# Gated RWKV6 block with a binarised FFN: single-precision projections and mixing, padded planes of R, split loads, attention on four array tiles

## The diff under test

Projections, rank products and mixing use single-precision operands as they are: `yh`, `yl`, `wp_h`, `wp_l`, `xph`, `xpl`, `xps`, `wmix` and their splits are gone. The first rank product of row 0 no longer folds mu0 into the weights; it uses `y0` like row 1. The mixing of two channels' worth (r with k, v with g) goes to 32-row groups of the array. R is written twice, once with the odd and once with the even heads' rows zeroed (`Rp`), and the levels read it in place; `Rx`, `Sx` and their copies are gone. The decay updates both planes. Attention of both head pairs is one step whose matmuls alternate over four quarters of the array; the token halves of the second pair come out swapped, which a permuted identity in `o_transpose` undoes. The w rank of the mixing is computed by token halves. x and the weights are loaded in more pieces, and small ones from ScalarE's queue. K, D and PT get a copy for each row. The orders on all engines are rewritten, and the matmuls that keep the array warm go from 9 before the last projection to 4 behind it.

```diff
-            def mix_rank(n, p):
-                for k in range(2):
-                    mm(dst[k], [(w[:, f, a, cols[k]], xh[:, p, a, t]) for f, t in ((0, now), (1, before))
-                                for a in range(HB) for w in (wmix_h, wmix_l)], stop=False)
-                for k, done in enumerate((xpw_psum, xp_psum)):
-                    mm(dst[k], [(wmix_h[:, f, a, cols[k]], xl[:, p, a, t]) for f, t in ((0, now), (1, before))
-                                for a in range(HB)], start=False).then_inc(done, 1)
             def rank(n, p):
-                for k, done in enumerate((xpw_psum, xp_psum)):
-                    mm(front_ps[:, k * T:(k + 1) * T],
-                       [(w[:, a, k * P:(k + 1) * P], y[:, a, :]) for a in range(HB)
-                        for w, y in ((wx0_h, y0_h), (wx0_l, y0_h), (wx0_h, y0_l))]).then_inc(done, 1)
+                mm(front_ps[:, T:2 * T], [(wx0_s[:, 0, 2 * R:], y0[:, 0, :])], stop=False)
+                for a in range(HB):
+                    for j in range(2):
+                        last = mm(front_ps[j * Q:(j + 1) * Q, 0:HT],
+                                  [(wx0_s[:, a, 0:2 * R], y0[:, a, j * HT:(j + 1) * HT])],
+                                  start=a == 0, stop=a == HB - 1)
+                last.then_inc(xpw_psum, 1)
+                mm(front_ps[:, T:2 * T], [(wx0_s[:, 1, 2 * R:], y0[:, 1, :])], start=False).then_inc(xp_psum, 1)
+            def mus_w(n, p):
+                for a in range(HB):
+                    for j in range(2):
+                        g, col = slice(j * Q, j * Q + R), j * BANK + a * HT
+                        last = mm(bank[:, col:col + HT], [(wx2_s[g, 0, a * P:(a + 1) * P], xpw[g, :])])
-            def mus(n, p, o):
-                for a in range(HB):
-                    last = mm(front_ps[:, a * T:(a + 1) * T], [(wx2_s[:, k, a * P:(a + 1) * P], xps[:, k, :])])
+            def mus(n, p, s):
+                bank, (*pair, a) = mus_bank(p, s + 1), PAIRS[s]
+                for side, k in enumerate(pair):
+                    g = slice(R * GROUP[k], R * GROUP[k] + R)
+                    last = mm(bank[:, side * T:(side + 1) * T], [(wx2_s[g, 1, a * P:(a + 1) * P], xp[g, :])])
-            def project(dst, cols, o):
-                return mm(dst, [(w[:, a, cols], y[:, o % 2, a * T:(a + 1) * T]) for a in range(HB)
-                                for w, y in ((wp_h, yh), (wp_l, yh), (wp_h, yl))])
+            def project(dst, cols, p, k):
+                return mm(dst, [(wp_s[:, a, cols], y[:, p, k, a, :]) for a in range(HB)])
             def v_proj(n, p, b):
                 for c in range(b * HC, (b + 1) * HC):
                     last = mm(proj_ps[:, (c % HC) * VD:(c % HC + 1) * VD],
-                              [(y[:, 1, a * T + c * P:a * T + (c + 1) * P], w[:, a, WV]) for a in range(HB)
-                               for y, w in ((yh, wp_h), (yh, wp_l), (yl, wp_h))])
+                              [(y[:, p, MV, a, c * P:(c + 1) * P], wp_s[:, a, WV]) for a in range(HB)])
             def level(n, p, l):
+                late = late_rows(p, l).rearrange("p h (c b) m -> p c h b m", c=NQ)
                 for i in range(NQ):
-                                  [(RK[pair, 1, i * Q:(i + 1) * Q],
-                                    Rx[pair, l % 2, i * HP * HALF:(i + 1) * HP * HALF])])
...
-            def attend(n, p, hp):
+            def attend(n, p):
                 for c in range(C):
-                    for h in range(hp * HP, hp * HP + HP):
-                        for j in range(2):
+                    for h in range(HP):
+                        for hp in range(2):
+                            for j in range(2):
+                                s, q = slice(j * Q, (j + 1) * Q), token_rows(hp, j)
+                                last = mm(back_ps[q, col:col + DV],
+                                          [(PT[s, p, (hp * C + c) * HP + h, :], vf[s, p, c, DV * head:DV * head + DV])],
+                                          start=False, stop=True)
-            def expand(n, p, l):
-                for h in range(NH):
-                    last = act.activation(dst, src, ACT.Copy)
             def r_out(n, p):
-                act.activation(rkF[:, 0, :], proj_ps[:, :], ACT.Copy).then_inc(r_ready, 1)
+                act.activation(Rp[:, p, 0, :], proj_ps[:, :], ACT.Identity, scale=even_s[:, 0:1])
+                act.activation(Rp[:, p, 1, :], proj_ps[:, :], ACT.Identity, scale=odd_s[:, 0:1]).then_inc(r_ready, 1)
-            def stack(n, p):
-                        sp.dma_start(xps[R * q:R * q + R, k, :], part[R * row:R * row + R, :])\
-                            .then_inc(xps_loaded[k], 16)
-            do(load_x, ROW0)
+            do(load_x, ROW0, 0)
+            do(load_x, ROW0, 1)
```

More of the change, by code:

```diff
@@ L183, in rwkv6_gated_ffn @@
-        w2_cols_loaded = sem("w2_cols_loaded")
+        warm_ready = sem("warm_ready")
         sign1_done = sem("sign1_done")
         sign2_done = sem("sign2_done")
-        w1_rows_loaded = sem("w1_rows_loaded")
         w2_abs_done = sem("w2_abs_done")
-        wx2_high = sem("wx2_high")
-        wx2_ready = sem("wx2_ready")
+        w2_halved = [sem(f"w2_halved{k}") for k in range(3)]
+        alpha1_sum = sem("alpha1_sum")
+        alpha1_ready = sem("alpha1_ready")
+        alpha2_sum = sem("alpha2_sum")
@@ L277, in rwkv6_gated_ffn @@
         st_ready = sem("st_ready")
-        sx_ready = [sem(f"sx_ready{b}") for b in range(2)]
         inter_psum = sem("inter_psum")
-        o_psum = [sem(f"o_psum{b}") for b in range(2)]
+        o_psum = sem("o_psum")
+        swap_ready = sem("swap_ready")
         osq_ready = [sem(f"osq_ready{b}") for b in range(2)]
@@ L295, in rwkv6_gated_ffn, with mus_bank @@
         out_tok = out.rearrange("b (c p) h -> b p c h", p=P)
+        PROJ = (("w1", 0), ("w2", 0), ("k", 0), ("r", 0), ("v0", 0), ("v1", 0), ("g0", 0), ("w1", 1), ("w2", 1),
+                ("g1", 0), ("k", 1), ("r", 1), ("v0", 1), ("v1", 1), ("g0", 1), ("g1", 1))
+        USE = {use: i for i, use in enumerate(PROJ)}
+        def mus_bank(p, s):
+            return back_ps if p == 0 and s % 2 == 0 else front_ps
         def wait(eng, s, value):
@@ L304, in blocks, with late_rows, decay_of, token_rows @@
             return ap.rearrange("p (b two m) -> p b two m", two=2, m=m)[:, :, half, :]
-        def decay_of(l, half):
+        def late_rows(p, l):
             m = 1 << l
-            return Dw[l][:, :].rearrange("p (b two) -> p b two", two=2)[:, :, half:half + 1]\
-                .to_broadcast([P, T // (2 * m), m])
+            return Rp[:, p, :, :].rearrange("p h (b two m) -> p h b two m", two=2, m=m)[:, :, :, 1, :]
+        def decay_of(p, l, half):
+            return Dw[l][:, p, :].rearrange("p (b two) -> p b two", two=2)[:, :, half:half + 1]
         ROW0, ROW1 = (1, 0), (2, 1)
+        def token_rows(hp, j):
+            return slice(Q, 2 * Q) if j != hp else slice(0, Q)
         def once(eng, s, n, value=1):
@@ L321, in do, with written, taken, add_x @@
             step(*row, *args)
[L324 to L340, removed]
+        def written(eng, use, p):
+            eng.wait_ge(proj_psum, USE[use, p] + 1)
+        def taken(eng, use, p):
+            eng.wait_ge(proj_taken, USE[use, p] + 1)
+        def add_x(eng, n, p, k):
+            step = {MW: 1, MR: 3, MK: 3, MV: 5, MG: 5}[k]
+            eng.wait_ge(yt_ready, STEPS * p + step)
+            eng.wait_ge(xnT_ready, 2 * n)
+            eng.tensor_tensor(y[:, p, k, :, :], y[:, p, k, :, :], xnT[:, p, :, 1:T + 1], ALU.add)\
+                .then_inc(y_ready[k], 1)
+        x_ps = ((ffn_ps[:, 0, :], ffn_ps[:, 1, :]), (proj_ps[:, :], hid_ps[:, :]))
         ffn_tok = ffn_ps[:, :, :].rearrange("p a t -> p (a t)").rearrange("p (c d) -> p c d", d=HID)
+        def by_block(ap):
+            return ap.rearrange("p (a t) -> p a t", a=HB)
         block = ctx.enter_context(nc.Block())
@@ L346, in _, with load_x @@
         def _(sp):
-            def load_x(n, p):
-                sp.dma_start(xt[:, p, :, :], x_tok[p]).then_inc(x_loaded[p], 16)
-            def stack(n, p):
[L354 to L360, removed]
-                        sp.dma_start(xps[R * q:R * q + R, k, :], part[R * row:R * row + R, :])\
-                            .then_inc(xps_loaded[k], 16)
+            def load_x(n, p, h):
+                half = slice(h * HC, (h + 1) * HC)
+                sp.dma_start(xt[:, p, half, :], x_tok[p][:, half, :]).then_inc(x_loaded[p][h], 16)
             def store(n, p, b):
@@ L390, in _, with load_small, x_out, x_high @@
         def _(act):
-            def x_high(n, p):
-                act.wait_ge(xnT_psum, n)
-                act.activation(xh[:, p, :, 1:T + 1], x_halves[p], ACT.Copy).then_inc(xh_ready, 1)
-            def x_out(n, p):
-                act.wait_ge(xnT_psum, n)
-                act.activation(xnT[:, p, :, 1:T + 1], x_halves[p], ACT.Copy).then_inc(xnT_ready, 1)
+            def load_small(n, p):
```

(260 more changed lines are left out.)

870 lines of the change are left out of this document (307 added, 563 removed).

## What the kernel has to compute

```python
xn = layernorm(x)                                  # x: (16, 512, 256)
delta = shift(xn) - xn                             # shift: the token before
xp = tanh((xn + delta * mu0) @ W_x0.T)             # rank 5 x 32
mu_i = xp_i @ W_x2_i.T + x_bias_i                  # i = r, w, k, v, g
r, k, v, g = ((xn + delta * mu_i) @ W_i.T ...)
w = -exp(tanh((xn + delta * mu_w) @ W_w1.T) @ W_w2.T + b_w2)
# per head (4 heads, keys of 32, values of 64), over the tokens:
o_t = r_t . (S + u * k_t v_t);  S = exp(w_t) * S + k_t v_t
s = (groupnorm(o) * gn_weight + gn_bias) * silu(g) @ W_o.T
h = gelu(xn @ binarize(w1).T + b1)                 # 1024 wide
out = x + s * silu(h @ binarize(w2).T + b2)
```

## Where the time went without the edit

| | before |
|---|---|
| time, median of 3 runs (us) | 146.6 (145.62 to 147.48) |
| span of the profiled execution, slowest core (us) | 144.1 (all cores 141.1 to 144.1) |
| granted TensorE clock, mean of that core | 0.913 |
| TensorE busy (us, share) | 110.9, 77% |
| VectorE busy | 103.6, 72% |
| ScalarE busy | 96.2, 67% |
| GpSimd busy | 85.1, 59% |
| chain that ended last: PE, DVE, ACT | 55%, 16%, 15% |

### Profiler output for the unedited kernel

The page is one execution under the profiler, slowest core; times in us unless marked ns, Lnnn a source line. Parts: engine busy times, 40 slices in busy tenths (PEclk is TensorE's granted clock), DMA queues, the critical chain, the costliest instruction groups (busy, mean ns, idle before and its releaser), DMA issues.

```text
span 144.1 us, 3022 instructions; the slowest of 8 cores (141.1 to 144.1 us)
## 1 busy us (share of the span) xinstructions
PE 110.9 (77%) x1157; PEld 67.6 (47%) x1157; DVE 103.6 (72%) x174; ACT 96.2 (67%) x148; POOL 85.1 (59%) x67
## 2 busy tenths in 40 slices
PE   3944966615996479399994997799959789999980
PEld 2312322401543146267451664665647456687560
DVE  0369979978835960977699947989584666858892
ACT  3015359597149797874868969968998998930700
POOL 4020564999447979129497479069689739269300
PEclk9998797765589999955999999999999999999998
DMA  2988999421000000002200000000000000000044
GB/s 78 209 262 266 330 337 295 138 55 39 5 0 0 0 0 18 0 21 50 54 10 0 7 0 5 0 5 0 0 5 2 5 0 5 2 5 0 0 146 146
DMA packets 7806, 8.99 MB, mean 62 GB/s; under 512 B 2288, under 2 KB 7024, under 8 KB 7408
## 3 DMA queue, kind: packets, MB, share of 16 engines
q1 hardware_dynamic: 7792, 8.80, 20.4%
HBM read 6.70 MB, written 1.05 MB: 54 GB/s over the span
## 4 chain that ended last, share of the span: by engine, by line
PE 55%; DVE 16%; ACT 15%; issue 7%; DMA 4%; POOL 1%; DVEq 0%; ACTq 0%; POOLq 0%
PE front_ps L1265 13%; PE back_ps L1265 12%; PE proj_ps L1265 11%; PE hid_ps L1265 10%; PE ffn_ps L1265 7%; ACT Rx L430 5%; DMA xt<-in_x 4%; DVE yt L905 2%; DVE yl L929 2%; ACT hh L411 2%; ACT hf L411 2%; DVE PT L1005 1%; ACT sign L558 1%; DVE St L1033 1%; PE back_ps L1276 1%
## 5 line engine op out<-in xcount | busy, mean ns | idle before, releaser
L702 POOL TENSOR_TENSOR hl<-hf,hh 128x512 f16<-128x512 f32 x16 | 21.0, 1314 | 11.7 <-ACT hf L411 11.4
L336 POOL TENSOR_TENSOR yy<-yt,xnT 128x1024 f32<-128x1024 f32 x10 | 22.8, 2285 | 5.2 <-PE proj_ps L1265 4.0
L430 ACT ACTIVATE Rx<-RK 32x256 f32<-32x256 f32 x48 | 20.1, 419 | 2.3 <-DVE RK L1019 1.4
L905 DVE SCALAR_TENSOR_TENSOR yt<-front_ps,xb_s,delta 128x512 f32<-128x512 f32 x20 | 14.0, 743 | 6.6 <-PE front_ps L1265 5.2
L1265 PE MATMUL hid_ps<-xh,sign 128*128 128x512 f16 x32 | 13.7, 427 | 3.1 <-ACT hf L411 2.0
L1265 PE MATMUL ffn_ps<-sign,hh 128*128 128x256 f16 x64 | 15.6, 283 | 0.0
L1265 PE MATMUL ffn_ps<-sign,hl 128*128 128x256 f16 x64 | 15.5, 282 | 0.0
L1005 DVE COPY_PREDICATED PT<-masks_s,back_ps 128x512 f32<-128x512 uint8 x12 | 10.9, 912 | 5.0 <-PE back_ps L1265 4.9
L411 ACT ACTIVATE hh<-hid_ps,b_s,alpha 128x512 f16<-128x512 f32 x16 | 12.4, 775 | 2.3 <-PE hid_ps L1265 1.8
L1265 PE MATMUL hid_ps<-xl,sign 128*128 128x512 f16 x32 | 13.6, 426 | 0.0
L1265 PE MATMUL back_ps<-Rx,RK 64*64 64x64 f32 x384 | 8.8, 232 | 5.5 <-DVE PT L1005 2.8
(11 more groups left out here) (147 smaller groups left out, 276.1 us busy)
## 6 DMA issues: line engine op xcount, KB each, us to landing
xt<-in_x SPq DMA_DIRECT2D x2, 512.0 KB, 6.5
Rx<-in_w_cols SPq DMA_DIRECT2D x1, 1024.0 KB, 9.3
vf<-in_w_rows SPq DMA_DIRECT2D x1, 1024.0 KB, 12.1
gate<-in_w_cols SPq DMA_DIRECT2D x1, 1024.0 KB, 14.6
out_y<-xt SPq DMA_DIRECT2D x4, 256.0 KB, 2.2
yt<-in_wx SPq DMA_DIRECT2D x1, 640.0 KB, 8.3
xps<-xph SPq DMA_DIRECT2D x16, 32.0 KB, 1.9
xps<-xpl SPq DMA_DIRECT2D x16, 32.0 KB, 1.9
```

Of the source, the lines that this page charges most:

```text
L336: eng.tensor_tensor(yy[:, o % 2, :].rearrange("p (a t) -> p a t", a=HB), yt[:, o % 2, :].rearrange("p (a t) -> p a t", a=HB), xnT[:, p, :, ...
L430: last = act.activation(dst, src, ACT.Copy)
L702: pool.tensor_tensor(hl[:, m % 2, :], hf[:, m % 2, :], hh[:, m % 2, :], ALU.subtract)\
L905: last = dve.scalar_tensor_tensor(yt[:, o % 2, a * T:(a + 1) * T], front_ps[:, a * T:(a + 1) * T], xb_s[:, a, k:k + 1], delta[:, p, a, :], ...
```

## Timing with the edit

New time over old: 1.049, so slower.

| | before | after |
|---|---|---|
| time, median (us) | 146.4 (145.6 to 147.5) | 153.5 (152.7 to 154.7) |
| ratio, 95% interval | | 1.049 [1.039, 1.059] |
| span of the profiled execution, slowest core | 144.1 | 152.9 |
| all cores | 141.1 to 144.1 | 138.2 to 152.9 |
| TensorE, VectorE, ScalarE, GpSimd busy (us) | 110.9, 103.6, 96.2, 85.1 | 124.6, 105.5, 58.7, 79.6 |

A forecast was written before the change was run, and what follows sets the result against it. The prediction took TensorE as waiting on ScalarE, VectorE and the DMA queue from 30 to 50 us, and full from 120 us. Sum: 146.6 + 6 - 11 - 3 = 138.6 us; predicted 138.5, between 131 and 148.

The forecast's parts named there:

- the late part of the kernel as full: From 120 us on, TensorE was said to be full, with no idle time.
- gave it 3 us back: On the late path, the expansions of R and their waits go: minus 3 us.
- plus 6 us: TensorE's total work, from projections, V, mixing, first rank, attention and filler matmuls, was to grow by about 6 us.
- a projection of two 512-column matmuls: Each projection on TensorE goes from 1.31 to 1.82 us; eight of them add 4.1 us.
- a mixing step of two 32-row matmuls side by side: Mixing on TensorE, if its row groups run side by side, goes from 2.2 to 4.6 us per row: plus 4.7.
- row 1's attention: Attention on TensorE, 2.01 us per row with pairs of tiles, should halve on four: minus 2 us.
- the w, k and r chain reaches the first level sooner: Before the first level, this chain arrives earlier, the reason given for filling 11 us of TensorE's waits.
- the waits of TensorE between 20 and 80 us: TensorE idles some 17 us there, of which 11 were expected to be filled.
- the 32-row matmuls one after another: Mixing matmuls run in sequence, adding 9 us more, absorbed by the late full stretch; time ends near 150 us.

## Review

### Why the prediction was wrong

The prediction was 138.5 us, faster with a chance of 0.68; the kernel took 153.5 us, 4.9% slower than before. The main cause is the new order on VectorE: the six decay products of row 1 stand ahead of the states of row 0 and, held up by GpSimd, take 7.0 us. TensorE waits for those states for 5.4 us and has a stretch at half clock with it. With these products moved behind the states, and nothing else changed, the kernel took 141.9 us (one of four executions, with mean clocks of 0.80 to 0.82 on one die, took 150.3). The second cause is a granted clock of 0.81 that comes with the single-precision projections: with the weights of r, k, v and g as zeros, and the same instructions, the kernel took 148.0 us, 5.5 us less, and with the projections alone in half precision no core showed it, though that kernel still took 149.7 us. With zero weights and the products moved it took 141.0 us, so that the order alone costs 7.0 us where no 0.81 comes, and the 0.81 costs 5.5 us in the order of the change.

- The step that failed with the largest price is one that the prediction put at nothing: the new order on VectorE. It named the late part of the kernel as full (10.00 of 10 us busy from 120 us on) and gave it 3 us back, while the change put a new wait of 5.4 us at 84 to 89 us, just ahead of the full part (8.7 to 10 of 10 us busy from 90 to 140), where little slack can take it up again. It cost 7.0 us.
- It kept the clock as it was and counted single-precision matmuls in time alone. This term, put at nothing too, measured 5.5 us. On the slowest core, 0.81 from 98 us on stretches the same projection from 1.73 to 2.10 us and the same eight `ffn2` matmuls from 0.98 to 1.16.
- It sized TensorE's work from single-precision and half-precision matmuls of before: plus 6 us. The sizes of the matmuls held, and TensorE's busy time rose by 3.3 to 6.8 us on the four cores without 0.81. On a core at full clock a projection of two 512-column matmuls took 1.73 us (1.82 forecast), a mixing step of two 32-row matmuls side by side 0.85 to 1.06 (0.91), row 1's attention 1.16 (half of 2.01). The chain of core 4, which ran at full clock from 86 us on, has two of them (start us, duration us, what; single precision shows as two records):

```profile
120.87 1.16 PE back_ps L1039 x64
...
125.61 1.73 PE proj_ps L1039 x4
```

- It held that the w, k and r chain reaches the first level sooner. It did: the first level began at 47.9 us, before at 64.6.
- The term that was mis-sized: it took the waits of TensorE between 20 and 80 us (17.3 us) as room, of which 11 would be filled, because the engines that prepare TensorE's operands lose work and the w, k and r chain comes sooner. TensorE's busy time there rose from 42.7 to 47.1 us on the slowest core, 4.4 and not 11 (3.4 to 6.3 on the cores without 0.81). ScalarE lost work, VectorE did not: 103.6 us before, 105.5 after. The prediction counted what leaves VectorE and not what grows there, nor what GpSimd does beside it; the step that multiplies R by the decay doubled in elements and went from 0.46 to 1.23 us, and the decay products went from 4.5 to 10.5 us for twelve.
- The way to the other side that it named, the 32-row matmuls one after another (150 us), did not happen (0.85 to 1.06 us for two, where 0.91 is one alone); the time came out on that side for other reasons.

With the wait and the 0.81 out of the way (products moved, zero weights) the kernel took 141.0 us, 2.5 us above the forecast and 4.1% [3.1, 5.1] below the kernel before; with its own weights and the products moved, 141.9 us against 146.2. So without the two new costs the gain was 4.2 us where 8 were forecast. On the slowest profiled core of the kernel with the products moved, TensorE worked 4.7 us more than before (110.9 to 115.6) and not 6, and its idle time fell by 8.4 us (33.2 to 24.8) and not 14 (the 11 and the 3). The order of one step and the clock took back more than the design gave.

### What to carry to other kernels

When a change moves a step forward in an engine's list, look for who waits on what now stands behind it, and price the step at what it takes beside the other engines, not at its shortest: six products of at most 256 columns took 7.0 us next to GpSimd. When work goes from half to single precision on eight cores, look at the granted clock of every core, not at the slowest core's page alone, and repeat the run with zero weights: the difference (153.5 to 148.0 us here) is then close to the price of the 0.81 clock, as zeros by themselves changed at most 0.9 us where it was absent (141.9 to 141.0). Compare cores of one execution first: the same program gave 138.2 and 152.9 us at once.

### What the runs showed of the hardware that was not expected

- A granted clock of 0.81 on part of the cores. Where it began in the profiled execution, the clock had come back from 0.50 to 1.00 3.5 to 6 us before and a single-precision projection had ended 1 to 2 us before (at 96.2 us on core 2, at 41.8 on core 6). Other projections at full clock on the same cores did not bring it. Of 32 core spans of the kernel after (four executions of eight cores), 22 lie at means of 0.81 to 0.87; of 64 with zero weights, none. On the profiled cores 2 and 3 it began at about 98 us and on 6 and 7 at 44 us, and held to the end but for stretches at 0.50.
- In every profiled execution that has it, it comes in pairs of neighbouring cores (0 and 1, 2 and 3, and so on). It came on cores 0 and 1 also where the two other cores of their die had rows of zeros.
- It comes and goes between executions: the kernel with the products moved had it in one of four, which took 150.3 us and not 142, with all four cores of one die at 0.80 to 0.82. What decides that is open; so is whether the restart after the stall takes part in it.
